# Constant matmuls into released PSUM banks during TensorE's waits

**Trace summary.** One profiled execution on the slowest core, in us unless ns is written; L12 is line 12 of the kernel. 1 busy time (PEld: TensorE's weight loads), 2 busy tenths in 40 slices (PEclk: granted clock), 3 DMA queues, 4 the chain that ended last, 5 costly groups with the idle time before them and its releaser, 6 DMA issues.

```text
span 675.6 us, 10867 instructions
## 1 busy us (share of the span) xinstructions
PE 552.7 (82%) x3915; PEld 441.7 (65%) x3915; DVE 467.8 (69%) x965; ACT 249.4 (37%) x446; POOL 317.7 (47%) x318
## 2 busy tenths in 40 slices
PE   2889899999997589788678999954668998869994
PEld 2666676887885267566457888843447887757772
DVE  4787775428435446788885698887685887766776
ACT  3355455222322245544122243321432443356440
POOL 7572511417647610564391786458161762631321
PEclk9999999979999758999687999975796998899996
DMA  8960000001200100000014135000100100000001
GB/s 210 277 165 25 25 1 2 24 0 48 71 23 1 47 1 1 1 2 2 23 43 90 48 95 148 24 24 17 31 0 1 48 1 0 1 1 1 3 17 47
DMA packets 9188, 26.87 MB, mean 40 GB/s; under 512 B 1968, under 2 KB 2736, under 8 KB 7856
## 3 DMA queue, kind: packets, MB, share of 16 engines
q1 hardware_dynamic: 9136, 26.19, 14.5%
HBM read 25.13 MB, written 1.05 MB: 39 GB/s over the span
## 4 chain that ended last, share of the span: by engine, by line
PE 58%; DVE 25%; POOL 6%; issue 5%; ACT 4%; DMA 0%; POOLq 0%; DVEq 0%; ACTq 0%
PE ps L584 16%; PE ps L615 8%; PE ps L395 3%; PE ps L544 2%; PE ps L429 2%; PE ps L480 2%; DVE stats L1558 2%; PE ps L457 2%; POOL xn L1323 2%; PE ps L462 2%; POOL rstd L1307 1%; PE ps L525 1%; DVE x L2132 1%; PE ps L954 1%; PE ps L868 1%
## 5 line engine op out<-in xcount | busy, mean ns | idle before, releaser
L584 PE MATMUL ps<-arena,whi 128*128 128x512 f32 x464 | 168.8, 426 | 8.5 <-DVE tmpf L1842 4.5
L1430 POOL TENSOR_TENSOR arena<-tmpf,arena 128x512 fp32r<-128x512 f32 x58 | 77.4, 1335 | 141.4 <-ACT arena L975 138.5
L975 ACT ACTIVATE tmpf<-ps 128x512 f32<-128x512 f32 (+1 forms) x122 | 79.5, 652 | 146.6 <-PE ps L584 101.4
L584 PEld LDWEIGHTS ps<-arena,whi 128*128 128x128 f32 x464 | 94.9, 205 | 30.4 <-DVE tmpf L1842 5.8
L615 PE MATMUL ps<-whi,arena 128*128 128x256 f32 x464 | 93.6, 300 | 9.5 <-POOL arena L1430 9.5
L584 PE MATMUL ps<-arena,wlo 128*128 128x512 f32 x232 | 96.8, 417 | 0.0
L615 PEld LDWEIGHTS ps<-whi,arena 128*128 128x128 f32 x464 | 78.6, 199 | 14.5 <-POOL arena L1430 11.5
L1307 POOL TENSOR_TENSOR rstd<-ve,half 128x2 f32<-128x2 f32 x32 | 22.9, 715 | 105.0 <-DVE ve L1567 100.5
L615 PE MATMUL ps<-wlo,arena 128*128 128x256 f32 x232 | 67.1, 289 | 0.0
L1856 DVE SCALAR_TENSOR_TENSOR tmpf<-tmpf,ps 128x512 f32<-128x512 f32 x42 | 28.8, 686 | 48.9 <-ACT tmpf L975 37.8
L1395 POOL TENSOR_TENSOR wlo<-raww,whi 128x768 fp32r<-128x768 f32 x29 | 56.3, 1943 | 2.4
(11 more groups left out here) (256 smaller groups left out, 1191.3 us busy)
## 6 DMA issues: line engine op xcount, KB each, us to landing
raww<-in_wff SPq DMA_DIRECT2D x29, 384.0 KB, 3.1
rawk<-in_k SPq DMA_DIRECT2D x32, 128.0 KB, 4.6
rawk<-in_k SPq DMA_DIRECT2D x16, 256.0 KB, 4.9
x<-in_x SPq DMA_DIRECT2D x4, 256.0 KB, 6.1
ctx<-in_ctx SPq DMA_DIRECT2D x1, 1024.0 KB, 8.3
ctxT<-in_ctxT SPq DMA_DIRECT2D x1, 1024.0 KB, 7.3
out<-x SPq DMA_DIRECT2D x4, 256.0 KB, 2.3
cb<-in_cb SPq DMA_DIRECT2D x1, 640.0 KB, 9.3
```

What stands on the lines that cost most here:

```text
L584: mm = pe.matmul(ps[:, bank, :], wt[:, w % WR, col + k * P:col + (k + 1) * P], xt[:, k, hh * HALF:(hh + 1) * HALF], start=n == 0, stop=n == 5)
L975: return nc.scalar.activation(out_, in_, func, **kw).then_inc(*tick)
L1430: nc.gpsimd.tensor_tensor(hlo[:, i % 3, :], tmpf[:, 2 + i % 2, :], hhi[:, i % 3, :].bitcast(F32), ALU.subtract).then_inc(*s.h_lo.tick(part ...
```

**Old kernel.**

| | us |
|---|---|
| time before, median of three runs | 681.46 (680.0 to 682.12) |
| the profiled execution's own time | 677.35 |
| its span in the profile | 675.6 |
| TensorE matmul busy | 552.7 (82%) |
| TensorE weight load busy | 441.7 (65%) |
| VectorE busy | 467.8 (69%) |
| ScalarE busy | 249.4 (37%) |
| GpSimd busy | 317.7 (47%) |

**Computes.**

```python
x = x + jnp.tanh(g_xattn[0]) * _L0_xattn_ref(_layernorm(x, axis=-1), ctx_2048, ctx_2048)  # causal softmax, 16 heads
x = x + jnp.tanh(g_ffn[0]) * _L0_ffn_ref(_layernorm(x, axis=-1), ...)    # shared MLP and one routed expert shape
x = x + jnp.tanh(g_xattn[1]) * _L1_xattn_ref(_layernorm(x, axis=-1), ctx_2048, ctx_2048, ...)  # mLSTM with gates Wi, Wf
x = x + jnp.tanh(g_ffn[1]) * _L1_ffn_ref(_layernorm(x, axis=-1), ...)    # 8 experts, top 2
x = x + jnp.tanh(g_xattn[2]) * _L2_xattn_ref(_layernorm(x, axis=-1), ctx_2048)  # product of two quantised operands
x = x + jnp.tanh(g_ffn[2]) * _L2_ffn_ref(_layernorm(x, axis=-1), ...)    # 8 experts, top 2, and a shared one
x = x + jnp.tanh(g_xattn[3]) * _L3_xattn_ref(_layernorm(x, axis=-1), ctx_2048, ctx_2048)  # softmax, 8 heads
x = x + jnp.tanh(g_ffn[3]) * _L3_ffn_ref(_layernorm(x, axis=-1), ...)    # int8-rounded linear layer
```

**Change tried.** A new function, `keep_clock(bank, count)`, waits until a bank is free and then multiplies the identity by 512 columns of a loaded constant (both bfloat16) into it `count` times. Nothing reads the products, and the next user of the bank starts its accumulation anew. It is called at fixed places of TensorE's program, 158 matmuls in all: 14 and 16 in the gate chain, 14 and 8 in the third attention, 14 and 6 before the first two batches' tokens of the third feed-forward, 14 (second feed-forward) and 16 (third) before the first routing weights, 8 (second) and 8 and 10 (third) before the last two batches' tokens, 4 before the second logits of each of three feed-forwards, and 18 before the last layer's second half.

```diff
+            def keep_clock(bank, count):
+
+                free(bank)
+                for n in range(count):
+                    pe.matmul(ps[:, bank, :], identb, cb[:, B_SEL:B_SEL + 512], start=True, stop=True)
+
...
             def feed_forward(part):
                 l = 2 * part + 1
                 if part == 2:
+                    keep_clock(bank_of["xT", part, 0], 14)
                     tokens_of(part, 0)
+                    keep_clock(bank_of["xT", part, 1], 6)
                     tokens_of(part, 1)
                     logits(part, 0)
...
                 def weights_T(half):
 
+                    if part and half == 0:
+                        keep_clock(3 if part == 1 else 7, 14 if part == 1 else 16)
                     pe.wait_ge(*s.tw_done.at(part, half if part else 0))
...
                     if i == SECOND[part]:
+                        if part:
+                            keep_clock(bank_of["xT", part, 2], 8)
                         tokens_of(part, 2)
+                        if part == 2:
+                            keep_clock(bank_of["xT", part, 3], 10)
                         tokens_of(part, 3)
+                        keep_clock(bank_of["lg", part, 1], 4)
                         logits(part, 1)
...
                 mm.then_inc(*s.pe_gate.tick())
+                keep_clock(3, 14)
                 for bank in (0, 1):
                     bank_read[bank] = s.gate_done.at("rows")
                 for g in range(3):
                     spread_queries(2, 0, g, 4 + g % 2)
+                keep_clock(3, 16)
                 pe.wait_ge(*s.gate_done.at("E"))
...
             def attention2():
                 for b in range(2):
+                    keep_clock(5, 8 if b else 14)
                     products2(b)
...
             def feed_forward3():
 
+                keep_clock(4, 18)
                 tokens3(2)
                 products3(2)
```

**Outcome.** Change in run time: -0.64%.

| | before | after |
|---|---|---|
| median, 18 executions each, us | 679.96 (674.5 to 682.89) | 676.32 (671.72 to 681.0) |
| ratio after / before | | 0.9936, 95% interval 0.9912 to 0.9961 |
| profiled execution, us | 677.35 | 671.72 |
| its span, us | 675.6 | 669.9 |
| mean granted clock over the span | 0.908 | 0.969 |

A forecast was written before the change was run, and what follows sets the result against it. TensorE was taken to bound most of the program, waiting on other engines and then working at half clock. Gains of 10.5 us less 1.5 gave 9 us less: 672.5 us, range 666 to 679, chance of faster 0.86.

The forecast's parts named there:

- The clock follows the waits, and fillers hold it: TensorE after waits on other engines: works at clock 0.50, 23 matmuls per 5 us against 46 at full clock.
- The other outcome that was named: Fillers at half clock, 16 taking 7.4 us in a 4.10 us wait; overruns at five places, 692 us; slower: chance 0.07.
- The fillers fit into their waits: At full clock 16 take 3.9 of 4.10 us, 14 take 3.5 of 4.02, 18 take 4.4 of 5.45.
- The 0.25 us of the forecast: Estimated time of one 512-column filler matmul at full clock, 0.46 us at half; 158 fillers take 39 us.
- Gate chain, forecast 3.0 us: From 237 us on, some 11 us of half-clock work would lose 5; query copies keep a part, so 3.0.
- Second and third feed-forward, forecast 2.0 and 3.0 us: Their first and second logits and first blocks gain 2.0 and 3.0 us.
- Last layer, forecast 2.0 us: Two products behind the wait gain 2.5 us, less what VectorE holds back, so 2.0.
- Overruns and delays, forecast 1.5 us in all: Overruns and the fillers before the logits cost 1.5 us, taken off the summed gains of 10.5.

**Why the direction was right and the size was half.**

The kernel became faster because matmuls in TensorE's waits kept its clock up: the mean granted clock rose from 0.908 to 0.969, and the gate chain and second attention alone became 5.7 us shorter in the trace. It became faster by only half of the forecast because of one of the fifteen filler calls, the 16 matmuls ahead of the third feed-forward's first routing weights. They were written into PSUM bank 7, which was not free: VectorE released it only 1.3 us after it had finished the weights that TensorE was waiting for. The weights' transposes went at 480.05 us though the weights were ready at 472.62. With bank 4 in that call and nothing else changed, the kernel took 667.93 us, 0.984 of the time before, where the change as made is at 0.9936. With that call alone added to the kernel before, bank 7 made it slower (1.008, interval 1.0049 to 1.0112) and bank 4 faster (0.9966, 0.9936 to 0.9997). One number doesn't fit: with the call left out of the change, the trace has that stage 5.73 us shorter, but the kernel took 673.95 us, a ratio of 0.9914 (0.9885 to 0.9943), only some 1.5 us less than the change as made. This gap stays open.

```profile
470.00:475.00 5.00, 0.91 (x3) 0.39 (x4) 3.53 (x14) 0.00 (x0) 0.00 (x0) 0.72 0.00 0
475.00:480.00 5.00, 5.00 (x15) 1.66 (x13) 0.00 (x0) 0.00 (x0) 0.00 (x0) 0.60 0.00 0
```

These are two stretches of 5 us of the changed kernel (columns: PE, PEld, DVE, ACT and POOL busy, granted clock, DMA share, GB/s). From 475 to 480 us TensorE is busy for all of 5.00 us, and every other compute engine for 0.00. A full TensorE looks like progress, but all its work there is filler, at a clock of 0.60, and everyone waits for it.

Point by point:

- **The clock follows the waits, and fillers hold it: right.** The mean granted clock rose from 0.908 to 0.969. Between 240 and 250 us it went from 0.50 (1.2 GHz) to 1.00 (2.4 GHz), and 5 us then held up to 49 matmuls where they had held 23. The other outcome that was named, fillers at half clock that overrun in some five places, came about only in the call told above (6.04 us for 16, where 7.4 were named); two others ran slow in part (5.31 us for 16, 4.85 us for 14) without a visible delay of more than about half a microsecond.
- **The fillers fit into their waits: right in nearly all calls.** 18 of them took 4.05 us in the last layer. The last takes 0.39 from start to end, so from the first start to the last it is 3.66 us, 17 steps of 0.215 us each. The Trainium skill's page "TensorE: Matmul & The Clock Gate", "Part 1: The HAM clock gate", states 215.7 ns from start to start for 512 columns at full clock; the trace agrees. The 0.25 us of the forecast were a little high.
- **Gate chain, forecast 3.0 us: too small by the trace, not refuted by the times.** That stage became 5.7 us shorter in the trace (111.34 to 105.63 us). With only the gate chain's two calls the kernel took 0.9943 of the time before (0.9917 to 0.9969), 3.9 us less and between 2.1 and 5.6, and its trace shows 105.69 us there. Query copies inside the stage were expected to keep a part; one wait of 2.14 us on them stayed as it was, and the work on both sides of it shrank.
- **Second and third feed-forward, forecast 2.0 and 3.0 us: the first failed, the second was hidden.** In the second, faster logits and a faster first block only lengthened the wait for the second routing weights (0.74 to 2.81 us), and the clock, which had held there before, fell behind that wait: the first two products back take 0.99 us instead of 0.59. With the third attention, which gained nothing (16.79 us from the last block to the next tokens in both traces), this stretch lost 0.9 us; it takes 135.1 to 136.1 us in three kernels with these fillers and 134.1 to 135.0 in five without. In the third, the start was 2.1 us shorter once the call used bank 4, and another 1.1 came from its second logits: near the 3.0, but only without the mistake above.
- **Last layer, forecast 2.0 us: right in the trace.** 11.20 to 9.45 us, 1.75 less; this call was not run alone. Both products run in 1.49 us instead of 2.74; VectorE takes 1.04 back as a new wait between them.
- **Overruns and delays, forecast 1.5 us in all: the step that failed.** One call alone cost 7.35 us (40.62 us for its stage, 33.27 with bank 4). The forecast compared the fillers' length with the length of the wait, and did not ask when the bank that they write is released, nor by whom.
- **Left out of the forecast:** the first feed-forward's second logits. Four fillers in a wait of 1.07 us keep the clock through the next block. Alone they gave a ratio of 0.997 (0.994 to 0.9999), some 2 us, barely clear of no change.

The forecast summed 10.5 us of gains and took off 1.5. With the bank of the one call mended the kernel was 10.9 us faster (0.984 of 680), so the gains came out near their sum, by other parts than forecast, and the deduction was the error: 1.5 us for all delays, where one call cost 7.35. That the measured time still lies in the forecast range of 666 to 679 us is owed to the width of the range and not to the sum.

**What to carry to other kernels.**

Fillers in a wait have a wait of their own: before a filler call goes in front of a semaphore wait, look up who releases its target, and where that release stands in that engine's order against the signal that is awaited. A target whose last reader runs behind the awaited signal turns a free filler into a delay of the release, plus the fillers, at the clock that has fallen meanwhile. Price a clock gain by the stage that ends next: it stays where TensorE's own work is the chain (second attention, last layer), and turns into a longer wait, behind which the clock may fall again, where another engine's chain ends the stage.

**What the runs showed of the hardware.**

The clock fell around a short wait. In the kernel before, it fell from 1.00 to 0.50 around a wait of 1.07 us with sixteen products of 16 columns behind it, and the next block's 5 us from 140 to 145 us ran at 0.50; four fillers in that wait held it at 1.00. Of the eight kernels profiled here, the four without these fillers all lost the clock around that wait, and the four with them all kept it.

Whether the clock falls also differs between executions where the code is the same. Behind a wait of 2.02 us for VectorE later in the first feed-forward, the kernel before had 1.00 from 170 to 175 us, and the one with only the four fillers 0.66:

```profile
170.00:175.00 5.00, 5.00 (x29) 4.35 (x28) 2.88 (x5) 1.75 (x3) 3.95 (x4) 1.00 0.17 63
```

```profile
170.00:175.00 5.00, 4.80 (x16) 3.92 (x17) 2.83 (x6) 1.75 (x3) 3.40 (x3) 0.66 0.26 80
```

The start differs as well: the same pair of products takes 0.78 us at 24.32 us in the kernel before and 0.49 us at 24.35 us in the one without the third feed-forward's call. The Trainium skill's page "TensorE: Matmul & The Clock Gate", "Part 1: The HAM clock gate", says that the number of slow matmuls at the start differs from run to run of one kernel; these traces agree.

A lower clock can also be the trace of a longer wait. From 30 to 40 us, where none of the kernels here differ, the kernel before kept 1.00, and the one without the third feed-forward's call had 0.83; under each stretch stand rows of its timeline, VectorE's and GpSimd's work and TensorE's wait for it:

```profile
30.00:40.00 10.00, 8.75 (x78) 6.43 (x77) 6.93 (x19) 5.83 (x9) 5.63 (x8) 1.00 0.84 128
```

```profile
33.01 0.20 DVE L1621 COPY nm<-nm 128x16 f32<-128x16 f32 x1
33.16 0.61 POOL L1331 TENSOR_SCALAR vaug<-ctx 128x512 f32<-128x512 f32 x1
...
33.27 0.39 PE L441 MATMUL ps<-cf,nm 128*16 128x128 f32 x2 [1.02 <-DVE nm L1621]
```

```profile
30.00:40.00 10.00, 7.67 (x58) 5.39 (x56) 5.66 (x9) 3.66 (x7) 4.35 (x5) 0.83 0.98 138
```

```profile
32.84 0.61 POOL L1350 TENSOR_SCALAR vaug<-ctx 128x512 f32<-128x512 f32 x1
32.87 1.51 DVE L1640 COPY nm<-nm 128x16 f32<-128x16 f32 x1
...
33.40 0.94 POOL L1505 MEMSET twT<- 128x1024 bf16 x1
...
34.44 0.48 PE L447 MATMUL ps<-cf,nm 128*16 128x128 f32 x2 [2.33 <-DVE nm L1640]
...
34.58 0.77 PE L463 MATMUL ps<-arena,kst 128*128 128x512 f32 x1
```

Of eight profiled executions, the four with 1.00 there reach the first feed-forward's second tokens at 134.6 to 134.9 us, the four with 0.83 at 137.5 to 138.4, some 3 us later. In those four, VectorE's copy of 16 columns took 1.50 to 1.53 us instead of 0.17 to 0.20, TensorE waited for it 2.3 us instead of 1.0, and the slow products came behind that longer wait. The long copy started just behind the start of a GpSimd instruction and ended within 0.05 us of the end of the next one (34.38 and 34.34 us above); that GpSimd held it back fits these times but was not tested. Such differences are a likely part of the spread of the changed kernel's executions (671.72 to 681.0 us), which was not tested by itself, and they are why a stage was compared here over several traces.
